# Attention phase rewritten: queries on partitions, one combined weight matrix, the first head's exponentials scaled on GpSimd

## The chip, the core and the metric

The kernel runs on one core of one Trainium2 chip. Its time is the device time of one execution in microseconds (us). The core's engines run side by side, each through a program of its own in order, and wait for each other by semaphores: TensorE (PE; its weight loads are shown apart as PEld), VectorE (DVE), ScalarE (ACT), GpSimd (POOL) and SyncE (SP), which here only issues transfers.

## What is computed

The input x is 8 batches of 1024 tokens of width 128. A block of mixture-of-experts (FFN1), an attention block, and a second one of experts (FFN2) follow each other, each on the layer norm of its input:

```python
x = x + 0.5 * ffn(layernorm(x))
y = layernorm(x); x = x + attn(y)
x = x + 0.5 * ffn(layernorm(x))
# attn(x), b batches, s = 1024, d = 128
xn = rms(x, w_norm_in)
probs = softmax(silu(xn.mean(1) @ router_w1) @ router_w2 + b2); p_medium, p_full = probs[:, 1], probs[:, 2]
ssm_out = ema over the tokens of xn, state = lam * state + (1 - lam) * xt
a1 = softmax(q1 k1^T / sqrt(32)); a2 = softmax(q2 k2^T / sqrt(32))   # q, k, v: xn @ [128, 32]
slr_out = ((a1 - slr_lam * a2) @ v) @ slr_wo
mixed = ssm_out + (p_medium + p_full) * slr_out        # last token: + p_full * landmark attention
out = x + rms(concat([mixed, xn]) @ mix_w, w_norm_out)
out = out + 0.1 * bus(out.mean(1))                     # three small matrices, one vector per batch
```

## The kernel before

The first expert phase (`moe_phase`, first=True) ends with a gather: SP loads two copies of each token's expert output from DRAM, eight token tiles (one batch) at a time (`sp_both`, L581), GpSimd adds the two (L585), VectorE adds them to x (`dve_both`) and takes the layer norm's statistics. `attention_constants` then splits and folds the weights, and `norm_phase` takes both norms' roots for all 64 tiles at once.

`attention_phase` works batch by batch. While a batch goes through 16 units of its second pass, the next batch's preparation and the previous batch's end stand between the units, by hand, in `pe_turn`, `act_turn`, `dve_turn` and `pool_turn`; `over_batches` runs these turns in pairs of batches in a loop. For each batch:

- Preparation: ScalarE normalizes (`act_y`, L1233, and `act_xn`, L1240), TensorE transposes, ScalarE copies the transposed tile and a rounded part of it (`act_xT`, L1189 and L1193; VectorE takes the rest), four projections of three matmuls per half give the two heads' Q and K (`pe_proj`, with VectorE's L1259), then values and router sums (`pe_v_r1`, from L1120) and the scan of the moving average (L1274).
- First pass: 16 times the scores of 128 queries against 1024 keys, only for the largest (`pe_p1`, L1165; `dve_p1`, L1334). The maxima are turned into one more row of Q (`pe_row`, `act_row`).
- Second pass: transposed scores, keys on partitions, 512 queries in the free axis (`pe_st`, L1348), exponentials of 1024 columns (`act_ex`, L1356), and the product with the values, which carry a column of ones for the sums (`pe_pv`, L1365). VectorE copies the result (`dve_ct`).
- End: a base, moving average times mixA plus xn times mixB, computed earlier (`pe_base`), plus both heads' products with a block matrix `Wc` of 258 columns, divided by their sums on VectorE (`pe_mix`, L1383; `dve_mix`, L1398 and on); squares on ScalarE, a power on GpSimd (L1414), the output scaling (L1419), the residual on GpSimd (`pool_x`, L1454), the bus (`pe_bus`, from L1429) and the last add with the next layer norm's statistics (`dve_x`, L1461 and L1472).

## Time and profile before

| | |
|---|---|
| time, median of 3 runs | 1876.76 us (1875.77 to 1889.45) |
| the profiled execution | 1876.12 us |
| its span | 1874.2 us |
| PE busy | 1488.1 us (79%) |
| PE weight loads | 975.0 us (52%) |
| DVE busy | 1156.9 us (62%) |
| ACT busy | 849.7 us (45%) |
| POOL busy | 663.6 us (35%) |

The span runs from the first to the last instruction of the profiled execution; busy shares are averages over three phases with different limits, so they are to be read stage by stage. "Granted clock" is the share of TensorE's full speed (2.4 GHz) that the chip gave it in a stretch. The row "L1365 PE MATMUL at_psC<-at_Ex,a_V" reads: line 1365 of the kernel, on TensorE, writes `at_psC` from `at_Ex` and `a_V`; "at_" are buffers of the attention phase, "a_" constants and Q, K, V.

### The profile page before, as it was taken

The page shows a single profiled execution, that of the slowest core. Times are in us where ns is not written, and L with a number is a line of the kernel's source. Part 1 is how long each engine was busy: PE and PEld are TensorE (multiplying, and loading weights), DVE is VectorE, ACT ScalarE, POOL GpSimd, SP SyncE. Part 2 cuts the span into 40 slices and gives each one's busy share as a digit, 9 for nine tenths or more (in the row PEclk, how much of TensorE's full clock was granted, in tenths as well). Part 3 has the DMA queues.
Part 4 walks back from the last instruction along what each step waited for, and adds up shares of the span by engine and source line. Part 5 has one row for each costly group of instructions (what it writes and reads, how often), then busy time and mean ns, then how long its engine had stood idle before and what let it go on. Part 6 is the DMA issues. An engine that isn't in the chain of part 4 may idle for free. (4 is left out here: it accounts for less than half of the span.)

```text
span 1874.2 us, 22502 instructions
## 1 busy us (share of the span) xinstructions
PE 1488.1 (79%) x6168; PEld 975.0 (52%) x6168; DVE 1156.9 (62%) x3200; ACT 849.7 (45%) x1751; POOL 663.6 (35%) x630
## 2 busy tenths in 40 slices
PE   2269998999902799999999999996319999899960
PEld 2257776777701444444544444442317777777750
DVE  7768886566554545666566666644637887566632
...
DMA packets 109414, 231.96 MB, mean 124 GB/s; under 512 B 15792, under 2 KB 65776, under 8 KB 98288
## 3 DMA queue, kind: packets, MB, share of 16 engines
...
q8 instruction: 45, 0.74, 0.2%
q14 instruction: 73, 0.60, 0.1%
q10 hardware_dynamic: 1088, 0.25, 0.1%
...
## 5 line engine op out<-in xcount | busy, mean ns | idle before, releaser
L563 POOL DMA_INDIRECT ytok<-ffn_ysb,ffn_rowid x312 | 312.0, 1000 | 322.6 <-ACT ffn_ysb L310 243.6
L508 DVE TENSOR_TENSOR ffn_hl<-ffn_h,ffn_hh 128x512 fp32r<-128x512 f32 x312 | 216.2, 693 | 166.1 <-ACT ffn_hh L296 164.0
L557 POOL DMA_INDIRECT xsort<-ffn_xnd,ffn_sidx x256 | 258.8, 1011 | 137.7 <-issue 77.1
L296 ACT ACTIVATE ffn_hh<-ffn_h 128x512 fp32r<-128x512 f32 x312 | 197.2, 632 | 227.8 <-DVE ffn_h L503 226.8
L1365 PE MATMUL at_psC<-at_Ex,a_V 128*33 128x512 f32 x512 | 266.1, 646 | 0.5 <-ACT at_Ex L1356 0.5
L503 DVE TENSOR_TENSOR ffn_h<-ffn_rg,ffn_psU 128x512 f32<-128x512 f32 x312 | 213.0, 683 | 70.8 <-PE ffn_psU L174 55.1
L289 ACT ACTIVATE ffn_rg<-ffn_psG 128x512 f32<-128x512 f32 x312 | 184.4, 591 | 71.9 <-PE ffn_psG L174 71.2
L1356 ACT ACTIVATE at_Ex<-at_psE 128x1024 f32<-128x1024 f32 x128 | 130.4, 1019 | 155.0 <-PE at_psE L1348 154.8
L1334 DVE TENSOR_REDUCE at_pmax<-at_psS 128x1 f32<-128x512 f32 x256 | 164.9, 685 | 49.7 <-PE at_psS L1165 48.2
L1414 POOL TENSOR_TENSOR at_rr<-at_ms,a_half 128x8 f32<-128x8 f32 x8 | 13.2, 1651 | 473.5 <-DVE at_ms L1410 473.5
L244 PE MATMUL ffn_psY<-ffn_hh,ffn_W 128*128 128x512 f32 x312 | 129.7, 416 | 13.4 <-ACT ffn_yTs L302 13.0
L172 PE MATMUL ffn_psG<-ffn_xsh,ffn_W 128*128 128x512 f32 x312 | 140.3, 450 | 0.0
L1165 PE MATMUL at_psS<-a_K,a_Q 96*128 96x512 f32 x256 | 121.0, 522 | 18.9 <-DVE at_pmax L1334 7.5
L173 PE MATMUL ffn_psG<-ffn_xsh,ffn_W 128*128 128x512 f32 x312 | 124.8, 400 | 0.0
L172 PE MATMUL ffn_psU<-ffn_xsh,ffn_W 128*128 128x512 f32 x312 | 124.6, 399 | 0.0
L174 PE MATMUL ffn_psU<-ffn_xsl,ffn_W 128*128 128x512 f32 x312 | 124.3, 398 | 0.0
L174 PE MATMUL ffn_psG<-ffn_xsl,ffn_W 128*128 128x512 f32 x312 | 123.9, 397 | 0.0
L173 PE MATMUL ffn_psU<-ffn_xsh,ffn_W 128*128 128x512 f32 x312 | 123.8, 397 | 0.0
L246 PE MATMUL ffn_psY<-ffn_hl,ffn_W 128*128 128x512 f32 x312 | 123.6, 396 | 0.0
L245 PE MATMUL ffn_psY<-ffn_hh,ffn_W 128*128 128x512 f32 x312 | 123.4, 396 | 0.0
L1365 PEld LDWEIGHTS at_psC<-at_Ex,a_V 128*33 128x33 f32 x512 | 49.2, 116 | 136.1 <-issue 123.6
L310 ACT ACTIVATE ffn_ysb<-ffn_psB,ffn_wgt 128x128 f32<-128x128 f32 x312 | 96.0, 365 | 6.0 <-PE ffn_psB L253 6.0
...
## 6 DMA issues: line engine op xcount, KB each, us to landing
...
ytok<-ffn_ysb,ffn_rowid POOLq DMA_INDIRECT x312, 3.3
...
```

What stands on the lines that cost most here:

```text
L172: nc.tensor.matmul(out, ah, bh, start=True, stop=False)
L173: nc.tensor.matmul(out, al, bh, start=False, stop=False)
L174: return nc.tensor.matmul(out, ah, bl, start=False, stop=True)
L289: nc.scalar.activation(rg[:, n % 2, :], psG[:, n % 2, 0:BLK], ACT.Relu).then_inc(relu_done, 1)
L296: nc.scalar.activation(hh[:, i % 2, f, :], h[:, n % 2, :], ACT.Copy).then_inc(hh_done, 1)
L503: nc.vector.tensor_tensor(h[:, n % 2, :], rg[:, n % 2, :], psU[:, n % 2, 0:BLK], ALU.mult).then_inc(hid_done, 1)
L508: nc.vector.tensor_tensor(hl[:, i % 2, f, :], h[:, n % 2, :], hh[:, i % 2, f, :].bitcast(F32), ALU.subtract).then_inc(hl_done, 1)
L557: pool.indirect_dma_start(xsort, bass.IndirectOffsetOnAxis(ap=sidx[:, t, r:r + 1], axis=0), xnd[:, ring(t), r, :], None).then_inc(scattere ...
L563: pool.indirect_dma_start(ytok, bass.IndirectOffsetOnAxis(ap=rowid[:, i, c:c + 1], axis=0), ysb[:, i % YR, c, :], None).then_inc(sent[i % ...
L1334: nc.vector.tensor_reduce(pmax[:, v, h:h + 1], psS[:, h, :], AX.X, ALU.max).then_inc(p1_done, 1)
L1356: nc.scalar.activation(Ex[:, u % 2, :], psE[:, u % 2, :], ACT.Exp, scale=SC).then_inc(ex_done, 1)
L1365: i = nc.tensor.matmul(psC[64 * m:64 * m + DH + 1, :], A["V1"][:, q, 2 * kp + j, :], Ex[:, u % 2, j * H:j * H + H], start=(kp == 0 and j = ...
```

## The change

The attention phase is written anew.

- The sum of the two copies, the statistics and the roots leave FFN1's end and `norm_phase` (which is gone) and are done per batch inside the attention phase, two batches ahead: SP loads (`sp_yy`), GpSimd adds twice (`pool_sum`), VectorE takes statistics (`dve_st`), GpSimd the roots as powers (`pool_roots`).
- Scores are computed once, for tiles of 128 queries (64 tiles), queries on partitions (`pe_s`). VectorE takes the negated row maxima (`dve_max`), ScalarE uses them as the exponential's bias and collects the row sums (`act_ex`). The coefficient of each head is its router weight over the sum (`dve_coef`). GpSimd multiplies the first head's exponentials by their coefficient (`pool_scale`), VectorE multiplies the second head's by theirs and adds the first's (`dve_pc`).
- The combined weights are transposed by eight TensorE transposes (`pe_pt`), copied by ScalarE (`act_pt`), and multiplied by the values once for both heads, two query tiles at a time (`pe_pv`, eight matmuls of 256 columns).
- The mix adds its three products in PSUM (`pe_mix`), with one folded 32x128 matrix `Wc`; VectorE copies the result (`dve_o`). The base buffers, the row of maxima and the ones column are gone. 1/sqrt(32) is folded into the projections' weights.
- Preparation becomes six steps (transposes; values, router sums and scan; four projections), placed behind tiles 0 to 5 of the batch before. The end of a finished batch stands behind tiles 2 to 7 of the next, its last add behind tile 0 of the one after. All 64 tiles are unrolled.

The diff, cut to its core:

```diff
         def dve_both(dve, k):
             dve.wait_ge(yy_done, k + 1)
             nc.vector.tensor_tensor(x_of(k), x_of(k), both(k)[:, 0, :, :], ALU.add).then_inc(x_done, 1)
-            if first:
-                dve.wait_ge(x_done, k + 1)
-                for t in range(8 * k, 8 * k + 8):
-                    i = nc.vector.bn_stats(bst[:, t, :], X[:, t, :])
-                i.then_inc(st_done, 1)
-                dve.wait_ge(st_done, k + 1)
-                for t in range(8 * k, 8 * k + 8):
...
-def norm_phase(nc, tag, persist, T, inner):
...
+        def sp_yy(sp, b):
+            if b >= 2:
+                sp.wait_ge(xc_done, b - 1)
+            for r in (0, 1):
+                rows = ytok[r * T:r * T + T, :].rearrange("(t p) d -> p t d", p=P)[:, b * TT:b * TT + TT, :]
+                sp.dma_start(yy[:, b % 2, r, :, :], rows).then_inc(yy_in[b % 2], 16)
+        def pool_sum(pool, b):
+            pool.wait_ge(yy_in[b % 2], 32 * (b // 2 + 1))
+            nc.gpsimd.tensor_tensor(yy[:, b % 2, 0, :, :], yy[:, b % 2, 0, :, :], yy[:, b % 2, 1, :, :],
+                                    ALU.add).then_inc(yy_done, 1)
+            pool.wait_ge(yy_done, b + 1)
+            nc.gpsimd.tensor_tensor(x_of(b), x_of(b), yy[:, b % 2, 0, :, :], ALU.add).then_inc(xc_done, 1)
+        def dve_st(dve, b):
+            dve.wait_ge(xc_done, b + 1)
...
-        def pe_p1(pe, b, q, v):
...
-            for h in (0, 1):
-                if v > 0:
-                    pe.wait_ge(p1_done, 2 * (UNITS * b + v) + h - 1)
-                nc.tensor.matmul(psS[:, h, :], A["Q"][0:R, q, m, tile_cols(t)], A["K"][0:R, q, m, half(h)],
-                                 start=True, stop=True).then_inc(p1_ready, 1)
...
+        def pool_roots(pool, b):
...
+            pool.wait_ge(st_done, b + 1)
+            if b >= 2:
+                pool.wait_ge(xn_done, 2 * b - 2)
...
+            link(nc.gpsimd.tensor_tensor(tmp[:, :], rstd[:, q, :], rstd[:, q, :], ALU.mult))
+            link(nc.gpsimd.tensor_tensor(tmp[:, :], tmp[:, :], var, ALU.mult))
+            link(nc.gpsimd.tensor_scalar(tmp[:, :], tmp[:, :], FP32_EPS, None, ALU.add))
+            link(nc.gpsimd.tensor_tensor(rmsin[:, q, :], tmp[:, :], A["half"][:, :], ALU.pow))
...
+        def psS_free(pe, b, step):
+            if step == 0:
+                pe.wait_ge(xTh_done, 2 * b + 2)
+            elif step == 1:
+                pe.wait_ge(v_done, b + 1)
+                pe.wait_ge(r1_copied, b + 1)
+            else:
+                pe.wait_ge(proj_done, 8 * b + 2 * (step - 1))
...
-        def dve_p1(dve, b, v):
...
-            for h in (0, 1):
-                dve.wait_ge(p1_ready, n + h + 1)
-                nc.vector.tensor_reduce(pmax[:, v, h:h + 1], psS[:, h, :], AX.X, ALU.max).then_inc(p1_done, 1)
...
+        def pe_s(pe, n):
+            b, t, q = n // TT, n % TT, n // TT % 2
+            for m in (0, 1):
+                if n >= 1:
+                    pe.wait_ge(ex_done[m], n)
+                if t == 0:
+                    pe.wait_ge(proj_done, 8 * b + 8)
+                for h in (0, 1):
+                    i = nc.tensor.matmul(psE[:, m, half(h)], A["Q"][0:R, q, m, tile_cols(t)], A["K"][0:R, q, m, half(h)],
+                                         start=True, stop=True)
+                i.then_inc(s_ready[m], 1)
+        def dve_max(dve, n, m):
+            dve.wait_ge(s_ready[m], n + 1)
+            nc.vector.tensor_reduce(nmax[:, n % 2, m:m + 1], psE[:, m, :], AX.X, ALU.max, negate=True).then_inc(max_done[m], 1)
+        def act_ex(act, n, m):
+            act.wait_ge(max_done[m], n + 1)
+            if n >= 2:
+                act.wait_ge(pc_done, n - 1)
+                if m == 1:
+                    act.wait_ge(pt_ready, n - 1)
+            nc.scalar.activation(Ex[:, n % 2, m, :], psE[:, m, :], ACT.Exp, bias=nmax[:, n % 2, m:m + 1],
+                                 accum_out=esum[:, n % 2, m:m + 1]).then_inc(ex_done[m], 1)
...
+        def dve_coef(dve, n):
+            dve.wait_ge(ex_done[0], n + 1)
+            dve.wait_ge(ex_done[1], n + 1)
+            nc.vector.reciprocal(rec[:, :], esum[:, n % 2, :]).then_inc(rec_done, 1)
+            dve.wait_ge(rec_done, n + 1)
+            dve.wait_ge(pl_done, n // TT + 1)
+            nc.vector.tensor_tensor(coef[:, n % 2, :], rec[:, :], pl[:, n // TT % 2, :], ALU.mult).then_inc(coef_done, 1)
...
+        def pool_scale(pool, n):
+            pool.wait_ge(coef_done, n + 1)
+            nc.gpsimd.tensor_scalar(Ex[:, n % 2, 0, :], Ex[:, n % 2, 0, :], coef[:, n % 2, 0:1], None,
+                                    ALU.mult).then_inc(sc_done, 1)
+        def dve_pc(dve, n):
+            dve.wait_ge(sc_done, n + 1)
+            dve.wait_ge(coef_done, n + 1)
+            nc.vector.scalar_tensor_tensor(out=Ex[:, n % 2, 1, :], in0=Ex[:, n % 2, 1, :], scalar=coef[:, n % 2, 1:2],
+                                           in1=Ex[:, n % 2, 0, :], op0=ALU.mult, op1=ALU.add).then_inc(pc_done, 1)
+        def pe_pt(pe, n):
+            pe.wait_ge(pc_done, n + 1)
+            for k in range(TT):
+                i = nc.tensor.transpose(psS[:, k // 4, tile_cols(k % 4)], Ex[:, n % 2, 1, tile_cols(k)], ident[:, :])
+            i.then_inc(pt_ready, 1)
+        def act_pt(act, n):
+            pair = n // 2
+            act.wait_ge(pt_ready, n + 1)
+            if pair >= 2:
+                act.wait_ge(pv_ready, pair - 1)
+            nc.scalar.activation(PT[:, pair % 2, :, tile_cols(n % 2)], psS[:, :, :].rearrange("p h (k c) -> p (h k) c", c=P),
+                                 ACT.Copy).then_inc(pt_done, 1)
+        def pe_pv(pe, pair):
+            q = pair // PR % 2
+            pe.wait_ge(pt_done, 2 * pair + 2)
+            pe.wait_ge(v_done, pair // PR + 1)
+            if pair >= 1:
+                pe.wait_ge(ct_done, pair)
+            for k in range(TT):
+                i = nc.tensor.matmul(psC[0:DH, 0:2 * P], A["V"][:, q, k, :], PT[:, pair % 2, k, :], start=k == 0, stop=k == TT - 1)
+            i.then_inc(pv_ready, 1)
...
+        def dve_ct(dve, pair):
+            dve.wait_ge(pv_ready, pair + 1)
+            if pair >= 2:
+                dve.wait_ge(mix_ready, pair - 1)
+            nc.vector.tensor_copy(CT[:, pair % 2, :], psC[0:DH, 0:2 * P]).then_inc(ct_done, 1)
...
+        def pe_mix(pe, pair):
+            b, q, p = pair // PR, pair // PR % 2, pair % PR
...
+                k, out = tile_cols(2 * p + j), psM[:, tile_cols(j)]
+                nc.tensor.matmul(out, ssmT[:, b % 3, k], A["mixA"][:, :], start=True, stop=False)
+                nc.tensor.matmul(out, xnT[:, b % 3, k], A["mixB"][:, :], start=False, stop=False)
+                i = nc.tensor.matmul(out, CT[:, pair % 2, tile_cols(j)], A["Wc"][:, :], start=False, stop=True)
+            i.then_inc(mix_ready, 1)
...
+        def dve_o(dve, pair):
+            q, p = pair // PR % 2, pair % PR
+            dve.wait_ge(mix_ready, pair + 1)
+            nc.vector.tensor_copy(O[:, q, 2 * p:2 * p + 2, :].rearrange("p t d -> p (t d)"), psM[:, 0:2 * P]).then_inc(o_done, 1)
...
+        def dve_x(dve, b):
+            dve.wait_ge(xa_done, b + 1)
+            dve.wait_ge(bus_ready, 4 * b + 4)
+            nc.vector.tensor_tensor(x_of(b), O[:, b % 2, :, :], psM[:, 0:D].unsqueeze(1).broadcast_to((P, TT, D)),
+                                    ALU.add).then_inc(xf_done, 1)
...
+            pe_s(pe, 0)
+            for n in range(NT):
+                b, t = n // TT, n % TT
+                if n + 1 < NT:
+                    pe_s(pe, n + 1)
+                if b + 1 < BATCH and 1 <= t <= STEPS:
+                    psS_free(pe, b + 1, t - 1)
+                elif n >= 1:
+                    pe.wait_ge(pt_done, n)
+                else:
+                    psS_free(pe, 0, STEPS - 1)
+                pe_pt(pe, n)
+                if t % 2 == 0 and n >= 2:
+                    pe_pv(pe, n // 2 - 1)
+                if b + 1 < BATCH and t < STEPS:
+                    pe.wait_ge(pt_done, n + 1)
+                    pe_step(pe, b + 1, t)
+                if t % 2 == 1 and n >= 3:
+                    pe_mix(pe, (n - 3) // 2)
+                if b >= 1 and t in (4, 5, 6, 7):
+                    pe_bus(pe, b - 1, t - 4)
...
+            for n in range(NT):
+                b, t = n // TT, n % TT
+                if n + 1 < NT:
+                    act_ex(act, n + 1, 0)
+                    act_ex(act, n + 1, 1)
+                act_pt(act, n)
+                if b + 1 < BATCH and t < STEPS:
+                    act_step(act, b + 1, t)
+                if t % 2 == 1 and n >= 3:
+                    act_sq(act, (n - 3) // 2)
+                if b + 2 < BATCH and t == 5:
+                    act_y(act, b + 2)
+                if b + 2 < BATCH and t == 6:
+                    act_xn(act, b + 2)
...
+                if n + 1 < NT:
+                    dve_max(dve, n + 1, 0)
+                    dve_max(dve, n + 1, 1)
+                    dve_coef(dve, n + 1)
+                if t % 2 == 0 and n >= 2:
+                    dve_ct(dve, n // 2 - 1)
+                if n + 1 < NT:
+                    dve_pc(dve, n + 1)
+                if b + 1 < BATCH and t < STEPS:
+                    dve_step(dve, b + 1, t)
+                if t % 2 == 1 and n >= 3:
+                    dve_o(dve, (n - 3) // 2)
+                if b + 2 < BATCH and t == 2:
+                    dve_st(dve, b + 2)
+                if b >= 1:
+                    if t == 2:
+                        dve_ms(dve, b - 1)
+                    if t == 3:
+                        dve_o2(dve, b - 1)
+                    if t in (4, 5, 6):
+                        dve_bus(dve, b - 1, t - 4)
+                if b >= 2 and t == 0:
+                    dve_x(dve, b - 2)
+                    dve_xst(dve, b - 2)
+            end = NT // 2 - 1
+            dve_x(dve, BATCH - 2)
+            dve_xst(dve, BATCH - 2)
...
+            for n in range(NT):
+                b, t = n // TT, n % TT
+                if n + 1 < NT:
+                    pool_scale(pool, n + 1)
+                if b + 2 < BATCH and t == 0:
+                    pool_sum(pool, b + 2)
+                if b >= 1 and t == 2:
+                    pool_rr(pool, b - 1)
+                if b + 2 < BATCH and t == 3:
+                    pool_roots(pool, b + 2)
+                if b >= 1 and t == 5:
+                    pool_x(pool, b - 1)
+                if b + 2 < BATCH and t == 6:
+                    pool_xr(pool, b + 2)
```

The next fences show the order on three engines around tiles 3 to 5 of a batch, far inside the loop. Names: `at_psE` scores, `at_Ex` exponentials, `at_psS` the bank of transposes and preparation steps, `at_PT` transposed weights, `at_psC` the product with the values, `at_projh` a projection's rounded part, `at_O` the block's output.

VectorE before, between two units of the loop in which the first pass of the next batch runs:

```order
L1441 ISA
L1443 TENSOR_SCALAR at_busc<-at_psM,at_ybus 128x1
L1333 ISA
L1334 TENSOR_REDUCE at_pmax<-at_psS 128x1
L1333 REGISTER_ALU
L1334 TENSOR_REDUCE at_pmax<-at_psS 128x1
```

VectorE after, from the maxima taken at tile 4 (those of tile 5) to the bus product behind the step:

```order
L1254 TENSOR_REDUCE at_nmax<-at_psE 128x1 x2
L1268 RECIPROCAL at_rec<-at_esum 128x2
L1271 TENSOR_TENSOR at_coef<-at_rec,at_pl 128x2
L1312 COPY at_CT<-at_psC 32x256
L1281 SCALAR_TENSOR_TENSOR at_Ex<-at_Ex,at_coef 128x1024
L1173 SCALAR_TENSOR_TENSOR a_Q<-at_projh,a_sgnQ,at_psS 96x512 x2
L1386 TENSOR_SCALAR at_busc<-at_psM,at_ysum 128x1
```

The first pass's maxima stood among other work, with nothing but the next one behind them; now each pair of maxima is followed by the coefficients and the weighted sum of the same tile, and a step of the coming batch comes only behind that.

TensorE before, one unit in which a projection of the next batch stands:

```order
L1348 MATMUL at_psE<-a_Q,a_K 128x512 x2
L1365 MATMUL at_psC<-at_Ex,a_V 33x512 x2
L1382 REGISTER_ALU
L1383 MATMUL at_psM<-a_Wc,at_CT 128x258
L1110 REGISTER_ALU
L1113 MATMUL at_psS<-at_xnTh,a_wpH 128x512
L1114 MATMUL at_psS<-at_xnTh,a_wpL 128x512
L1115 MATMUL at_psS<-at_xnTl,a_wpH 128x512
```

TensorE after, tile 4 of a batch:

```order
L1248 MATMUL at_psE<-a_K,a_Q 128x512 x4
L1287 MATMUL at_psS<-ident,at_Ex 128x128 x8
L1305 MATMUL at_psC<-at_PT,a_V 32x256 x8
L1132 MATMUL at_psS<-at_xnTh,a_wpH 128x512
L1133 MATMUL at_psS<-at_xnTh,a_wpL 128x512
L1134 MATMUL at_psS<-at_xnTl,a_wpH 128x512
...
L1368 MATMUL at_psM<-a_ones,at_O 128x1 x8
L1248 MATMUL at_psE<-a_K,a_Q 128x512 x4
```

Before, transposed scores alternate with the product with the values of the unit before, then comes the preparation; now a tile has scores of the next tile, eight transposes of the combined weights, the product for a pair of tiles, a preparation step, the bus sums, and only then the scores of the tile after.

GpSimd after, from tile 4 of a batch to tile 0 of the next:

```order
L1275 TENSOR_SCALAR at_Ex<-at_Ex,at_coef 128x1024 x2
L1396 TENSOR_TENSOR at_O<-X,at_O 128x1024
L1275 TENSOR_SCALAR at_Ex<-at_Ex,at_coef 128x1024
L1082 TENSOR_TENSOR X<-X,at_Y 128x1024
L1275 TENSOR_SCALAR at_Ex<-at_Ex,at_coef 128x1024 x2
L1019 TENSOR_TENSOR at_yy<-at_yy 128x1024
L1022 TENSOR_TENSOR X<-X,at_yy 128x1024
```

GpSimd, which before had three operations per batch, now has one scaling per tile, and its adds of 1024 columns (output, residual, and the two of the load) stand behind a scaling and ahead of the next one.

## Rows read from the trace of the kernel before

**Rows 1.** Timeline, region's edges: start us, us, engine, line, out<-in, count [idle before<-releaser].

```profile
528.01 25.97 SPq L581 DMA_DIRECT2D ffn_ysb<-ytok  x16
...
534.42 2.34 POOL L585 TENSOR_TENSOR ffn_ysb<-ffn_ysb 128x1024 f32<-128x1024 f32 x1 [7.79 <-DMA ffn_ysb<-ytok]
...
538.03 2.34 POOL L585 TENSOR_TENSOR ffn_ysb<-ffn_ysb 128x1024 f32<-128x1024 f32 x1 [1.27 <-DMA ffn_ysb<-ytok]
...
571.82 0.27 DVE L952 MEMSET a_Wc<- 128x258 f32 x1 [6.31 <-PEq L1713]
...
578.49 0.20 DVE L895 TENSOR_SCALAR at_v<-stats 128x64 f32<-128x64 f32 x1 [0.74 <-PEq L911]
...
586.83 3.18 ACT L1233 ACTIVATE at_Y<-X,at_yscale 128x128 f32<-128x128 f32 x8 [4.43 <-DVE at_yscale L1224]
...
594.44 0.69 ACT L1193 ACTIVATE at_xnTh<-at_psS,a_w_in 128x512 fp32r<-128x512 f32 x1
...
660.08 1.02 ACT L1356 ACTIVATE at_Ex<-at_psE 128x1024 f32<-128x1024 f32 x1
...
1301.23 2.19 DVE L1419 SCALAR_TENSOR_TENSOR at_O<-at_O,at_rr,a_w_out 128x128 f32<-128x128 f32 x8 [1.76 <-POOL at_rr L1414]
...
1314.14 0.64 DVE L1472 BATCH_NORM_AGGREGATE at_mv<-at_bst 128x2 f32<-128x6 f32 x8
```

**Rows 2.** Windows: stretch, us, PE, PEld, DVE, ACT, POOL busy, clock, DMA, GB/s.

```profile
917.00:1004.00 87.00, 84.36 (x297) 41.16 (x297) 54.17 (x144) 36.64 (x76) 6.33 (x3) 0.90 0.00 1
```

**Rows 3.** Groups by line and form: busy us, mean ns of one, idle before.

```profile
L1365 PE MATMUL at_psC<-at_Ex,a_V 128*33 128x512 f32 x512 | 266.1, 646 | 0.5 <-ACT at_Ex L1356 0.5
...
L1356 ACT ACTIVATE at_Ex<-at_psE 128x1024 f32<-128x1024 f32 x128 | 130.4, 1019 | 155.0 <-PE at_psE L1348 154.8
...
L1259 DVE SCALAR_TENSOR_TENSOR a_K<-at_projh,a_sgnK,at_psS 96x512 fp32r<-96x512 f32 x32 | 23.2, 744 | 8.3 <-ACT at_projh L1199 8.3
...
L1454 POOL TENSOR_TENSOR at_O<-X,at_O 128x1024 f32<-128x1024 f32 x8 | 18.9, 2359 | 82.3 <-PE at_psM L1429 47.8 <-issue 22.9 <-ACT at_Y L1233 11.5
...
L1274 DVE TENSOR_TENSOR_SCAN at_ssmT<-a_lambdas,at_ema_in 128x1024 f32<-128x1024 f32 x8 | 18.3, 2292 | 0.3
...
L1414 POOL TENSOR_TENSOR at_rr<-at_ms,a_half 128x8 f32<-128x8 f32 x8 | 13.2, 1651 | 473.5 <-DVE at_ms L1410 473.5
...
L1398 DVE RECIPROCAL at_rec<-at_psM 128x2 f32<-128x2 f32 x64 | 10.8, 168 | 74.2 <-PE at_psM L1383 74.1
...
L1461 DVE TENSOR_TENSOR at_O<-at_O,at_psM 128x1024 f32<-128x1024 f32 x8 | 9.8, 1221 | 3.1 <-PE at_psM L1437 3.0
...
L945 POOL MEMSET a_mpad<- 128x1552 f32 x1 | 1.4, 1391 | 9.8 <-POOLq L1713 9.8
...
L840 POOL TENSOR_SCALAR_AFFINE_SELECT ffn_tri<-ffn_tri 128x128 f32<-128x128 f32 x2 | 0.6, 292 | 0.1
```

**Rows 4.** Timeline in a steady batch, TensorE and one VectorE copy.

```profile
924.54 1.87 PE L1120 MATMUL at_psS<-a_wv,at_xnT 128*128 128x32 f32 x16
...
930.24 0.16 DVE L1286 COPY at_ysum<-at_psS 128x1 f32<-128x1 f32 x1 [2.71 <-PE at_psS L1127]
...
943.16 3.62 PE L1365 MATMUL at_psC<-at_Ex,a_V 128*33 128x512 f32 x4
...
949.33 1.91 PE L1365 MATMUL at_psC<-at_Ex,a_V 128*33 128x512 f32 x4
...
951.16 1.95 PE L1429 MATMUL at_psM<-a_ones,at_O 128*128 128x1 f32 x16
```

**Rows 5.** Windows with the granted clock: at the front's projections, first pass, loop.

```profile
595.00:599.00 4.00, 2.93 (x6) 1.82 (x6) 1.44 (x2) 0.85 (x3) 0.00 (x0) 0.50 0.00 0
599.00:604.00 5.00, 4.02 (x12) 2.10 (x12) 2.97 (x4) 2.52 (x5) 0.00 (x0) 0.96 0.00 0
...
620.00:645.00 25.00, 22.01 (x35) 9.46 (x35) 20.79 (x35) 0.00 (x0) 0.00 (x0) 0.50 0.00 1
...
943.00:947.00 4.00, 4.00 (x6) 0.83 (x6) 3.56 (x12) 0.44 (x1) 0.00 (x0) 0.50 0.00 0
```

892 lines of the change are left out of this document (312 added, 580 removed).

## The prediction

> **What bounds the kernel now.** I read the windows view by stage first, then the chain of waits, then the groups by line. The two expert stages are not touched, so all that can change lies between the last scatter of the first one (528.01) and the last statistics before the second (1314.14 + 0.64 = 1314.8): 786.8 us of the span of 1874.2 [rows 1]. In its steady part one batch takes 87.0 us, TensorE is busy in 84.4 of them at a granted clock of 0.90, VectorE in 54 and ScalarE in 37 [rows 2]. So TensorE bounds the loop, and its work is there to be cut. The costliest single group is the product of exponentials and values, 512 records with a mean of 646 ns in L1365 [rows 3]; besides, every score is computed a second time (L1165) only for the row maxima that VectorE takes (L1334). Ahead of the loop, the first scores' exponential comes at 660.08, 132 us after the stretch begins, and the first split input of the projections at 595.1 [rows 1]: for 67 us nothing of the attention reaches TensorE.
>
> **What the change removes and adds.** Scores are computed once, not twice; 64 row tiles of 128 queries are worked one after the other, and each tile passes through all engines in one chain. The sum against the span has three pieces: a front, the loop over tiles, a tail.
>
> *Front.* Block end and constants stay (gaps of 6.3 and 6.7 us, from 571.82 and 578.49 [rows 1]); then the two norm roots and the sum over all tokens go, and only batch 0 is loaded. From 528.0: 6.2 + 6.7, first load 6.4 (528.01 to 534.42), two GpSimd adds of 2.34 with a gap 4.8 [rows 1], statistics 2.4 (aggregation 0.64 [rows 1], the eight passes ahead of it 1.8 by estimate), eight small GpSimd operations of which two are powers of 1.65 each [rows 3], est. 4.8, Y to split inputs 8.3 (586.83 to 595.1 [rows 1]) plus 1.0 for a third ScalarE copy, router step 5.7 from its first matmul to the vector copies [rows 4] plus an estimated 1.85 for a chain of small VectorE steps and 2.3 of scan [rows 3], four projection steps of an estimated 4.6, first scores to weighted exponentials with Y of batch 1 and its GpSimd add in the way, an estimated 13. That is 82.2: the loop begins at 610, where the old one had its first exponential at 660.08.
>
> *One tile of the loop.* VectorE does, in program order, the two row maxima of the next tile, the two coefficients, then the weighted sum, and it waits inside that list for ScalarE (exponentials) and for GpSimd (the scaling). Two maxima over 1024 columns: 1.22 (as the 1024-column add of L1461) and 1.14 for the one right behind it, an estimate; the second exponential 1.02 (L1356) and an estimated 0.20 for the accumulator's read behind it; reciprocal and product 0.36 (L1398); GpSimd's scaling P; the weighted sum 1.28, chosen between that add and twice the 744 ns that this operation takes for 512 columns (L1259); handovers, an estimated 0.17 in all [rows 3]. That is 5.4 + P. Nothing hides any of it, since the next maxima stand behind the weighted sum in VectorE's queue.
>
> GpSimd's scaling P is in no row. One-tensor work on GpSimd: a memset of 1552 columns takes 1.39, so 0.92 for 1024; the affine select, which reads and writes a tile, takes 0.29 for 128 columns, about 1.6 for 1024. A two-tensor add of 1024 takes 2.36 [rows 3]. I take 1.3, between the two that move at most one tensor in; the ends are 0.92 and 2.36. The tile then takes 6.7, eight of them 53.6. (The Trainium skill, GPSIMD Engine Reference, Engine selection, calls one-input work on GpSimd roughly line-rate against twice VectorE's time for two inputs, and its section Elementwise gives 1.03 cycles per element: P would be an estimated 1.0 by it, and the sum some 12 us lower. No row here shows that operation.)
>
> *What stands between the tiles.* In six of eight tiles VectorE next does a step for the coming batch, behind TensorE and ScalarE, and none of that fills the gaps above, since it stands after the weighted sum. At TensorE's full clock, beyond 6.7: position 0, split inputs behind two rounds of three ScalarE copies, then the finished batch's residual add and statistics (1.22 + 2.3), 7.0; position 1, the router sums cannot start before ScalarE's copy of the transposed tile at 4.6, take 5.7 and are followed by 1.85 + 2.3 of VectorE and a copy, 8.2; position 2, router softmax, two projections of 0.74, statistics 2.3, 5.5; position 3, two projections, copy, the eight scalings by the output norm 2.2, 5.2; positions 4 and 5, projections, and the next scores queued on TensorE behind the bus sums (1.95 [rows 4]), 2.7 and 2.8; position 6, Y of 3.2 on ScalarE ahead of the exponentials, 1.8; position 7, a copy and a bus product ahead of the scores, 1.5. Sum 34.7, so a batch takes 88.3.
>
> *TensorE's clock.* At half clock the same work is longer: four records of L1365 took 3.62 at 943.16 and 1.91 at 949.33 [rows 4], with 0.50 granted at the first [rows 5]; the second took half as long. Eight products of 256 columns per pair of tiles are then 7.2 instead of 3.8, and on even positions TensorE does them ahead of the step's matmuls and of the next scores, which VectorE waits for. Following each position with the half-clock rows gives 111. Which level holds? It was 0.50 at 595, 0.96 behind that, under back-to-back projection matmuls, and again 0.50 through 620 to 645, where pairs of matmuls waited for VectorE's reductions [rows 5]. That is 1.2 against 2.4 GHz. The new loop waits for VectorE in every tile but has dense bursts of 4 to 9 us on even ones, so I expect both levels, and take a third of the way: 88.3 + 8 = 96.3 per batch.
>
> *Loop and tail.* Batch 0 has no finished batch behind it (-9), batch 1 none at position 0 (-3.5), batch 6 loads none (-4), batch 7 has no steps (61 in all): 7 x 96.3 + 44.5 = 718. From the last weighted sum, by estimates: transposes 1.5, copy 1.05, products 5.3, copy 0.5, mix 2.0, copy 0.45, squares and power 2.9; then from the output scaling at 1301.23 to the end as now, 13.6 less a 0.7 copy: 27. The region: 82.2 + 718 + 27 = 827 against 786.8, so +40. The span becomes 1914.6, and with the 1.9 that lie around the span (1876.12 - 1874.2) the time is 1916.5. The profiled execution is 0.6 under the median of the three runs. So 50 us gained ahead of the loop and about 8 in the tail are more than spent in the loop: the bound moves from TensorE's throughput to a chain through four engines.
>
> **Rivals.**
>
> *TensorE stays at full clock* (the other side). The batch is 88.3, the last 57, region 767, time 1856. It decides at 90.4 per batch, where the two kernels are equal. For it: the steady loop of before keeps 0.90 [rows 2], and the new one runs the same projections and sums in it. Against it: 620 to 645 [rows 5]. With P at 0.92 as well it is 1841.
>
> *GpSimd's bulk adds hold up VectorE.* Behind the scaling GpSimd's queue has the load's adds (position 0), the output add (5) and the residual add (6), each 2.36, and they start as soon as the scaling ends, when VectorE wants to read its two inputs. If they exclude each other, positions 5 and 6 lose 2.35 each and position 0 about 1: +36 over the kernel, 1953. For it: the add at 538.03 starts 1.27 after the one of 534.42 ended, about the length of VectorE's two-input add (1.22, L1461 [rows 3]), which runs in between; against it, its row names the DMA as what it waited for, and 1 MB in the 3.61 from one to the next is 290 GB/s, a rate that loads can set [rows 1]. The Trainium skill (SBUF — State Buffer, two separate sides) says that the port pair shared by VectorE and GpSimd is locked for a whole instruction when VectorE reads two SBUF inputs; by that rule this rival holds.
>
> *TensorE falls to half clock for good.* 111 per batch, time 2024. It decides above 100, where the slower half of my bounds begins.
>
> *GpSimd's scaling costs what its add costs*, P = 2.36: 1.06 more on the some 45 tiles whose end VectorE sets, +47, 1964. At P = 0.92 it is 15 less, 1901.
>
> That the change doesn't do what it says (old pass kept, or TensorE still the bound) I exclude from the order of instructions: the second score pass is gone on TensorE.
>
> **How the numbers follow.** The forecast, both clock levels mixed, 92 to 100 per batch: 0.40, of which 0.15 lie within 1% (below 93 per batch). Full clock 0.25, of which 0.18 more than 1% faster. Exclusion on the port 0.15, half clock 0.10, slow scaling 0.10. About 1% (1857 to 1895) is what a measurement of this kernel can tell from no change. Faster 0.18, same 0.22, slower 0.60. The range for 8 in 10 runs from 1845 (full clock, quick scaling) to 2010 (nearly all at half clock, or two of the slow rivals together); the forecast's own is 1885 to 1945.
>
> **What would show it.** Between 528 and the first 1024-column exponential about 75 us, not 132; per batch 92 to 100 us, with VectorE waiting in each tile for ScalarE, then for GpSimd's scaling of 0.9 to 1.6; TensorE's busy share well under the old 0.97 with a granted clock between 0.6 and 0.9 in the loop; on even positions the maxima wait for scores, on position 1 the vector copies wait 3 us or more for the router sums. A batch under 90, or scores ready ahead of every maximum at 1.00, would make the forecast wrong on the fast side; a clock of 0.5, a scaling over 2 us or a weighted sum that waits 2 us behind GpSimd's adds, on the slow side.

## The result, and the profile after

The changed kernel takes 2025.97 us (median of 4, 2023.58 to 2027.77) against 1880.43 us before: 1.077 times as long, 95% interval 1.072 to 1.081. It is slower, as forecast, but by 145 us and not by 40, and outside the range of 1845 to 2010. The profiled execution took 2025.67 us with a span of 2023.9, 109.3 above the forecast span of 1914.6.

The page of the changed kernel: span, busy time by engine, and the costliest groups of the attention phase (line, engine, operation, out<-in, count, busy us, mean ns of one, idle time ahead and what ended it).

```profile
span 2023.9 us, 22305 instructions
...
PE 1441.3 (71%) x6294; PEld 1091.3 (54%) x6294; DVE 1187.5 (59%) x2924; ACT 913.6 (45%) x1907; POOL 916.2 (45%) x764
...
L1275 POOL TENSOR_SCALAR at_Ex<-at_Ex,at_coef 128x1024 f32<-128x1024 f32 x64 | 182.0, 2844 | 482.6 <-DVE at_coef L1271 482.6
...
L1281 DVE SCALAR_TENSOR_TENSOR at_Ex<-at_Ex,at_coef 128x1024 f32<-128x1024 f32 x64 | 120.3, 1879 | 121.3 <-POOL at_Ex L1275 121.2
L1254 DVE TENSOR_REDUCE at_nmax<-at_psE 128x1 f32<-128x1024 f32 x128 | 150.1, 1214 | 22.1 <-PE at_psE L1248 22.1
```

Two rows stand out. GpSimd's scaling (L1275) takes 2.84 us, above both of its bounds, even above the two-tensor add of 2.36 [rows 3]. And the weighted sum (L1281) has a mean of 1.88 where 1.28 was taken. VectorE waits 121 us for the scaling, but only 22 for scores.

Where the 109 us are: the edges of the three pieces, in the timeline of the changed kernel (start us, us, engine, line, operation, out<-in, count, idle before).

```profile
545.46 24.50 SPq L1015 DMA_DIRECT2D at_yy<-ytok  x8
...
604.39 1.11 ACT L1262 ACTIVATE at_Ex<-at_psE,at_nmax 128x1024 f32<-128x1024 f32 x1 [2.86 <-DVE at_nmax L1254]
...
609.88 2.34 POOL L1082 TENSOR_TENSOR X<-X,at_Y 128x1024 f32<-128x1024 f32 x1 [30.62 <-ACT at_Y L1067]
612.20 2.86 POOL L1275 TENSOR_SCALAR at_Ex<-at_Ex,at_coef 128x1024 f32<-128x1024 f32 x1
615.09 1.29 DVE L1281 SCALAR_TENSOR_TENSOR at_Ex<-at_Ex,at_coef 128x1024 f32<-128x1024 f32 x1 [7.89 <-POOL at_Ex L1275]
...
1432.13 1.28 DVE L1281 SCALAR_TENSOR_TENSOR at_Ex<-at_Ex,at_coef 128x1024 f32<-128x1024 f32 x1 [0.33 <-POOL at_Ex L1275]
...
1462.11 0.64 DVE L1411 BATCH_NORM_AGGREGATE stats<-at_bst 128x2 f32<-128x6 f32 x8
```

The front runs from 528.0 to the end of the first weighted sum at 616.4: 88.4 us, 6.2 over the forecast 82.2: the first load starts 4.6 later than summed, and from the first scores (602.4) to the weighted exponentials it is 14.0 where 13 were taken, with GpSimd's residual add in both. The loop runs to 1433.4: 817 us against 718. The tail takes 29.3 against 27. So 99 of the 109 us are in the loop.

One steady batch of 109.5 us of the changed kernel, cut at the ends of its weighted sums, the first two without a step, then steps 0 to 5 (stretch, us, PE, PEld, DVE, ACT, POOL busy, granted clock, DMA share, GB/s); it answers to [rows 2].

```profile
921.70:930.40 8.70, 4.53 (x20) 3.60 (x20) 4.08 (x7) 3.25 (x5) 2.84 (x1) 0.56 0.00 1
930.40:942.90 12.50, 10.39 (x42) 6.75 (x42) 6.56 (x8) 6.92 (x16) 6.16 (x3) 0.76 0.00 0
942.90:958.00 15.10, 5.75 (x26) 5.29 (x27) 10.68 (x26) 4.03 (x7) 5.08 (x2) 0.51 0.25 71
958.00:975.40 17.40, 17.06 (x69) 12.40 (x68) 8.84 (x22) 4.89 (x13) 2.84 (x1) 0.64 0.00 0
975.40:988.90 13.50, 5.14 (x20) 3.43 (x20) 8.63 (x34) 5.03 (x10) 5.73 (x3) 0.70 0.00 0
988.90:1005.00 16.10, 15.89 (x67) 11.69 (x68) 8.37 (x20) 5.72 (x12) 7.40 (x9) 0.72 0.01 2
1005.00:1016.70 11.70, 6.97 (x30) 5.05 (x28) 7.35 (x9) 4.43 (x7) 5.16 (x2) 0.85 0.00 0
1016.70:1031.20 14.50, 10.31 (x36) 6.28 (x36) 8.19 (x12) 9.20 (x25) 5.17 (x2) 0.76 0.00 1
```

The engines take turns. TensorE is full in the tiles that hold the router step and the second projection (17.06 of 17.40, 15.89 of 16.10), and idle for most of the tiles ahead of them (5.75 of 15.10, 5.14 of 13.50), while VectorE works there and waits in the full ones. Over the batch TensorE is busy in 76 of 109.5 us, where it was in 84 of 87 [rows 2]. The clock goes between 0.51 and 0.85 from tile to tile.

How a tile runs, in the timeline of the changed kernel:

```profile
925.48 0.17 DVE L1268 RECIPROCAL at_rec<-at_esum 128x2 f32<-128x2 f32 x1 [1.34 <-ACT at_Ex L1262]
...
926.21 2.84 POOL L1275 TENSOR_SCALAR at_Ex<-at_Ex,at_coef 128x1024 f32<-128x1024 f32 x1 [5.62 <-DVE at_coef L1271]
...
929.09 1.28 DVE L1281 SCALAR_TENSOR_TENSOR at_Ex<-at_Ex,at_coef 128x1024 f32<-128x1024 f32 x1 [2.98 <-POOL at_Ex L1275]
...
936.66 2.84 POOL L1275 TENSOR_SCALAR at_Ex<-at_Ex,at_coef 128x1024 f32<-128x1024 f32 x1 [7.61 <-DVE at_coef L1271]
...
939.33 0.41 DVE L1312 COPY at_CT<-at_psC 32x256 f32<-32x256 f32 x1 [2.76 <-PE at_psC L1305]
...
939.47 2.38 POOL L1019 TENSOR_TENSOR at_yy<-at_yy 128x1024 f32<-128x1024 f32 x1
...
939.67 3.26 DVE L1281 SCALAR_TENSOR_TENSOR at_Ex<-at_Ex,at_coef 128x1024 f32<-128x1024 f32 x1
```

In the first tile VectorE waits 1.34 for the exponentials and 2.98 for the scaling, and the sum takes 1.28: the chain as it was drawn, with a longer P. In the second the wait is put down to the copy of the product (L1312), which stands ahead of the sum in VectorE's queue: 2.76 for TensorE, in the same time as the scaling's 2.84. And here GpSimd's add starts at 939.47, the sum 0.20 later, and the sum takes 3.26. Behind it, VectorE's split of the transposed tile (a subtraction of two SBUF tensors of 512 columns, L1189) starts at 942.86, beside the load's second add, and takes 2.83; in the kernel before the split took 0.69 each time.

### The profile page after: what moved, and what is told of

It is laid out like the page before. It is cut to its first block and busy times, and to the rows that moved or that the text cites. A ratio compares the mean times of both kernels' runs of the same rounds, so it can differ in the third digit from the quotient of the medians.

```text
span 2023.9 us, 22305 instructions
## 1 busy us (share of the span) xinstructions
PE 1441.3 (71%) x6294; PEld 1091.3 (54%) x6294; DVE 1187.5 (59%) x2924; ACT 913.6 (45%) x1907; POOL 916.2 (45%) x764
## 5 line engine op out<-in xcount | busy, mean ns | idle before, releaser
L1275 POOL TENSOR_SCALAR at_Ex<-at_Ex,at_coef 128x1024 f32<-128x1024 f32 x64 | 182.0, 2844 | 482.6 <-DVE at_coef L1271 482.6
L557 POOL DMA_INDIRECT xsort<-ffn_xnd,ffn_sidx x256 | 263.9, 1031 | 137.5 <-issue 77.4
L1262 ACT ACTIVATE at_Ex<-at_psE,at_nmax 128x1024 f32<-128x1024 f32 x128 | 142.3, 1112 | 207.3 <-DVE at_nmax L1254 207.3
L1281 DVE SCALAR_TENSOR_TENSOR at_Ex<-at_Ex,at_coef 128x1024 f32<-128x1024 f32 x64 | 120.3, 1879 | 121.3 <-POOL at_Ex L1275 121.2
L1254 DVE TENSOR_REDUCE at_nmax<-at_psE 128x1 f32<-128x1024 f32 x128 | 150.1, 1214 | 22.1 <-PE at_psE L1248 22.1
L1287 PE MATMUL at_psS<-ident,at_Ex 128*128 128x128 f32 x512 | 103.4, 370 | 64.5 <-DVE at_Ex L1281 42.6
L1305 PE MATMUL at_psC<-at_PT,a_V 128*32 128x256 f32 x512 | 139.7, 434 | 0.0
L1287 PEld LDWEIGHTS at_psS<-ident,at_Ex 128*128 128x128 f32 x512 | 88.0, 195 | 88.6 <-issue 55.4
```

The costliest lines, as they stand in the source:

```text
L557: pool.indirect_dma_start(xsort, bass.IndirectOffsetOnAxis(ap=sidx[:, t, r:r + 1], axis=0), xnd[:, ring(t), r, :], None).then_inc(scattere ...
L1254: nc.vector.tensor_reduce(nmax[:, n % 2, m:m + 1], psE[:, m, :], AX.X, ALU.max, negate=True).then_inc(max_done[m], 1)
L1275: nc.gpsimd.tensor_scalar(Ex[:, n % 2, 0, :], Ex[:, n % 2, 0, :], coef[:, n % 2, 0:1], None, ALU.mult).then_inc(sc_done, 1)
L1287: i = nc.tensor.transpose(psS[:, k // 4, tile_cols(k % 4)], Ex[:, n % 2, 1, tile_cols(k)], ident[:, :])
```

## The experiments

Three explanations had to be told apart: the scaling's length, the exclusion of VectorE and GpSimd, and TensorE with its low clock. A fourth, the order of the queues, came out of the first four runs. Times are medians of four runs; the kernel before took 1878 to 1884 us beside them.

**Half the scaling** (e1_half):

```diff
-nc.gpsimd.tensor_scalar(Ex[:, n % 2, 0, :], Ex[:, n % 2, 0, :], coef[:, n % 2, 0:1], None,
+nc.gpsimd.tensor_scalar(Ex[:, n % 2, 0, 0:H], Ex[:, n % 2, 0, 0:H], coef[:, n % 2, 0:1], None,
```

> GpSimd scales only the first 512 of the 1024 columns of the first head's exponentials; the other half stays unscaled, so part of the computation is left out. Theory (the scaling stands in the chain of every tile): its 2.84 us become about 1.45, and the time falls by 1.4 for each of some 55 to 64 tiles, so by 75 to 90, to 1936 to 1951. Rival (TensorE's steps at a low clock set the tile, the scaling lies beside them): at most 20 us less. A fixed cost per GpSimd operation would show as a scaling well above 1.45.

1971.86 us, 54 less than the change. GpSimd's scalings in this run, minimum, median and maximum in ns:

```profile
L1275 POOL TENSOR_SCALAR at_Ex<-at_Ex,at_coef x64: 1562/1562/1575, 614.7 to 1377.6; 128x512 f32<-128x512 f32 x64
```

From 2.842 to 1.562 for 512 columns less: 2.5 ns per column and 0.28 fixed. The time fell by 1.28 on 42 tiles' worth (54.1 / 1.28), not on 55 to 64. So the scaling counts as if it stood in the chain of two tiles in three.

**Adds that wait for the weighted sum** (e2_guard):

```diff
                 if b + 2 < BATCH and t == 0:
+                    pool.wait_ge(pc_done, n + 2)
                     pool_sum(pool, b + 2)
...
                 if b >= 1 and t == 5:
+                    pool.wait_ge(pc_done, n + 2)
                     pool_x(pool, b - 1)
                 if b + 2 < BATCH and t == 6:
+                    pool.wait_ge(pc_done, n + 2)
                     pool_xr(pool, b + 2)
```

> GpSimd's large adds (load sum, output, residual) wait until the weighted sum of the tile before them has ended. Theory (VectorE's operation with two SBUF inputs and GpSimd's add exclude each other): the 20 weighted sums of 3.1 to 3.4 us become 1.28, worth 2.0 each, 41 in all; part of it comes back where the adds then meet VectorE's other two-input work behind the sum, so 1985 to 2005. Rival (those sums are long for another cause, such as their inputs or TensorE's reads): they stay at 3.1 or more and the time stays or rises with the later adds, 2020 to 2050.

1997.85 us, 28 less. The weighted sum and the split of the transposed tile in this run; the first row is by group from 700 to 1300 us, the second gives minimum, median and maximum in ns:

```profile
L1281 DVE SCALAR_TENSOR_TENSOR at_Ex<-at_Ex,at_coef 128x1024 f32<-128x1024 f32 x46 | 58.9, 1281 | 92.1 <-POOL at_Ex L1275 91.7
```

```profile
L1189 DVE TENSOR_TENSOR at_xnTl<-at_xnT,at_xnTh x16: 686/2023/2834, 570.0 to 1251.3; 128x512 fp32r<-128x512 f32 x16
```

All sums are back at 1.28, where the changed kernel had 64 x 0.595 = 38 us more. But the load's adds, which now come later, meet the split behind the sum more: its mean goes to 1.87, from 1.49 in the changed kernel and 0.69 in the kernel before. So 28 and not 41 were gained, and over the 16 splits some 19 us of the exclusion are still there. The exclusion is shown: the weighted sums are long where an add stands beside them and short where it does not. (The Trainium skill, SBUF — State Buffer, Who interferes with whom, says that a VectorE instruction with two SBUF inputs contends with a GpSimd instruction that reads SBUF and that the second to start is blocked; the trace agrees: a sum that starts 0.20 behind an add takes 3.26 and not 1.28.)

**Scaling on VectorE** (e3_vec), with the adds waiting:

```diff
-            pool.wait_ge(coef_done, n + 1)
-            nc.gpsimd.tensor_scalar(Ex[:, n % 2, 0, :], ...
+            dve.wait_ge(coef_done, n + 1)
+            nc.vector.tensor_scalar(Ex[:, n % 2, 0, :], ...
```

> As the kernel with the waiting adds, and the scaling of the first head is done by VectorE, right behind the coefficients, in place of GpSimd. Theory (the scaling's length is what the chain pays): 2.84 and two handovers become 0.6 to 1.25 on VectorE, 1.7 to 2.3 less for each of 64 tiles, 110 to 150 under the kernel with the waiting adds: 1840 to 1890. Rival (TensorE and its clock bound the loop): not more than 40 under it, above 1945.

**No scaling** (e4_diag), with the adds waiting: transposing is a product with a diagonal matrix that holds the first head's coefficient.

```diff
+            nc.vector.tensor_scalar(diag[:, n % 2, :], ident[:, :], rec[:, 0:1], pl[:, n // TT % 2, 1:2], ...
...
-                i = nc.tensor.transpose(psS[:, k // 4, tile_cols(k % 4)], Ex[:, n % 2, 1, tile_cols(k)], ident[:, :])
+                i = nc.tensor.matmul(psS[:, k // 4, tile_cols(k % 4)], Ex[:, n % 2, 1, tile_cols(k)], diag[:, n % 2, :], ...
```

> No scaling pass at all: VectorE forms the second head's exponentials times the ratio of the coefficients minus the first head's, and TensorE's transposes become products with a diagonal matrix that holds the first head's coefficient (128 columns, built on VectorE while it waits for the second exponential). Adds wait as above. Theory (chain): 2.84 plus handovers go from each tile, 64 x 3 = 190 under the kernel with the waiting adds, given back 0.8 per tile by longer transposes only where TensorE sets the end: 1790 to 1850, under the kernel before. Rival (TensorE bounds once the chain is short): above 1880, with TensorE busy over 0.9 of the loop.

1945.41 and 1919.58 us: 52 and 78 under the kernel with waiting adds, where 110 to 150 and 148 to 208 were expected. Both expectations missed. VectorE does the scaling in 0.75:

```profile
L1275 DVE TENSOR_SCALAR at_Ex<-at_Ex,at_coef 128x1024 f32<-128x1024 f32 x48 | 36.2, 754 | 1.9
```

and without any scaling the wait for the copy of the product, which had lain beside it, stays and grows, from 39.0 us between 700 and 1300 in the kernel with waiting adds to 63.8 in the kernel with the diagonal matrix:

```profile
L1316 DVE COPY at_CT<-at_psC 32x256 f32<-32x256 f32 x25 | 10.3, 411 | 63.8 <-PE at_psC L1309 63.6
```

So on even tiles TensorE's product had lain beside the scaling. In a steady batch of the kernel with the diagonal matrix TensorE is full in the tile of the router step, which takes 21.8 us there (21.60 busy) against 17.4 in the changed kernel.

**The copy behind the sum** (e5_ct), on the kernel with the diagonal matrix: `dve_ct` moves behind `dve_pc`.

> As the kernel with the diagonal product, but VectorE copies the product with the values behind the weighted sum, not ahead of it. Theory (on every second tile the weighted sum waited for that copy, and the copy for TensorE's product, so this wait had hidden the scaling): the weighted sums of even positions come 2 to 4 us earlier, and if they set what follows, the time falls by 40 to 70, to 1850 to 1880. Rival (the next scores stand behind the product and the step in TensorE's queue, so the earlier sum waits again for scores): 1905 to 1920, with the idle time of VectorE moved from the copy to the row maxima.

1922.90 us, 3 more: no gain, as the rival had it. VectorE waits elsewhere instead (between 700 and 1300 its idle time ahead of the projections' additions grows from 25 to 31 us and ahead of the split from 7 to 19, ahead of the maxima only from 15 to 19, and 48 stay ahead of the copy). What the next tile waits for stands elsewhere.

**The order of the queues** (e6_order with GpSimd's scaling, e7_order_diag with the diagonal matrix). TensorE does the scores of the tile after the next ahead of the step; VectorE takes maxima right behind the weighted sum, and the copy and the step behind the maxima; the adds wait in both:

```diff
                 if t % 2 == 0 and n >= 2:
                     pe_pv(pe, n // 2 - 1)
+                if n + 2 < NT:
+                    pe_s(pe, n + 2)
...
                 if n + 1 < NT:
-                    dve_max(dve, n + 1, 0)
-                    dve_max(dve, n + 1, 1)
                     dve_coef(dve, n + 1)
+                    dve_pc(dve, n + 1)
+                if n + 2 < NT:
+                    dve_max(dve, n + 2, 0)
+                    dve_max(dve, n + 2, 1)
                 if t % 2 == 0 and n >= 2:
                     dve_ct(dve, n // 2 - 1)
-                if n + 1 < NT:
-                    dve_pc(dve, n + 1)
...
+                act_pt(act, n)
-                if n + 1 < NT:
-                    act_ex(act, n + 1, 0)
-                    act_ex(act, n + 1, 1)
-                act_pt(act, n)
+                if n + 2 < NT:
+                    act_ex(act, n + 2, 0)
+                    act_ex(act, n + 2, 1)
```

> GpSimd scales as in the change, its adds wait as in the kernel with the waiting adds, and only the order is other: TensorE computes the scores of the tile after the next ahead of the preparation step, VectorE takes their maxima right behind the weighted sum, and does the step behind these maxima, while ScalarE makes the exponentials; the residual of batch 1 stands behind the first scaling on GpSimd. Theory (the steps stand in the chain because the next scores come behind them in TensorE's queue): the exponentials' 1.3 us per tile and 2 to 5 us on the positions with steps go, 15 to 25 per batch, to 1830 to 1900. Rival (the length of the scaling and the clock set the loop): within 25 of 1998.

> The same order together with the diagonal product in place of the scaling. Theory: VectorE's own work, about 63 us per batch, or TensorE's, about 75, sets the loop, so 75 to 85 per batch against 99: 1750 to 1820, under both kernels. Rival (clock): TensorE at about 0.7 sets it, 95 or more per batch, 1890 to 1920.

1954.16 us, 44 under the kernel with waiting adds, and 1904.96 (1893.26 to 1909.18), 15 under the one with the diagonal matrix. Both are less than expected; the second lies where its rival, TensorE's clock, had put it. And part of both is not the order of the scores: in this order the splits no longer meet an add (0.69 each, where they took 1.87 and 1.84), which is 18 to 19 us of VectorE's time. A reason, in the timeline of the second:

```profile
889.81 2.35 DVE L1255 TENSOR_REDUCE at_nmax<-at_psE 128x1 f32<-128x1024 f32 x2 [5.44 <-PE at_psE L1249]
```

On even tiles the scores now stood behind the product (4.36 us there) in TensorE's queue.

**More work for TensorE** (e8_warm), on the changed kernel: 4 and 8 small matmuls into an unused part of a bank, ahead of the transposes and of the step.

> The changed kernel with 12 more small matmuls per tile on TensorE, of the identity into a part of a bank that nothing reads, 4 ahead of the transposes and 8 ahead of the step, where TensorE waits. Theory of the prediction (the low clock makes the steps of even positions longer and so costs 8 us or more per batch): the granted clock in the loop rises from 0.69 to 0.9 or more and the time falls by 50 to 100, to 1925 to 1975. Rival (other engines' work sets the tiles, TensorE only waits for them): the clock rises and the time stays within 20 of 2026, or rises by up to 60 with the matmuls' own length.

2056.35 us, 30 more. The two tiles of a steady batch in which TensorE was full, in this run:

```profile
963.90:981.00 17.10, 17.10 (x78) 12.73 (x79) 8.70 (x20) 4.70 (x12) 2.85 (x1) 0.67 0.00 0
...
996.00:1012.10 16.10, 15.91 (x68) 11.32 (x69) 8.34 (x19) 4.54 (x10) 7.39 (x9) 0.70 0.01 2
```

The mean clock from 700 to 1300 rose from 0.68 to 0.83, but not in these two tiles (0.67 and 0.70 against 0.64 and 0.72), which took 17.1 and 16.1 as before; the others ran at 0.76 to 1.00. The tile without a step took 8.6 at 1.00, where it took 8.7 at 0.56; taken together, the six tiles in which TensorE waits grew by 4 us with the added matmuls, as the rival had it. So a higher clock where TensorE waits brought nothing that shows beside the cost of the matmuls, and the run leaves open what it is worth in the two full tiles.

**Less work for TensorE** (e13_short), on the changed kernel: it does only one of the three matmuls of each projection and one of the three products of the mix, and leaves out the rest.

> The changed kernel with only the first of the three matmuls of each projection, and of the mix only the product with the folded matrix, so part of the computation is left out. This takes some 2.5 us per step of four and 2.8 per pair of tiles of TensorE's work at half clock, about 21 per batch, as much as the full clock would give back over the loop (76 busy at 0.69). Theory of the prediction (TensorE's length on the step positions is on the path, and with it the clock): most of it shows, 80 to 150 less, to 1875 to 1945. Rival (the path runs through VectorE, ScalarE and GpSimd, TensorE's matmuls fit into their waits): 0 to 40 less, 1985 to 2026.

1990.95 us, 35 less, inside its rival's range. The estimate of 21 us of TensorE per batch was too high: a steady batch has 63.8 us of it against 76.0, and the clock from 700 to 1300 fell to 0.63. Of these 12 us, 4 came back per batch (105.7 against 109.5), 3 of them in the tile with the second projection (13.0 against 16.1); the other tiles stayed within 0.7. So what was left out had been on the path there, and hardly elsewhere. For the clock itself, two rows of the changed kernel's tail show one product of the mix at either level:

```profile
1435.92 0.80 PE L1328 MATMUL at_psM<-a_mixA,at_ssmT 128*128 128x128 f32 x2
...
1445.54 0.49 PE L1328 MATMUL at_psM<-a_mixA,at_ssmT 128*128 128x128 f32 x2
```

From start to end a mix takes 3.8 us at the low level and 2.2 at the high one, scores 2.1 and 1.1; these two stand in both full tiles, and half a projection in one, which is 6 us per batch by estimate, transposes and product left aside. No run here held the clock at 1.00 in those tiles, so the 6 stays an estimate.

**Scores ahead of the product** (e9_early), on the reordered kernel with the diagonal matrix: `pe_s(pe, n + 2)` moves from behind `pe_pv` to ahead of it.

> As the kernel with the new order and the diagonal product, but TensorE does the scores of the tile after the next right behind the transposes, ahead of the product with the values (whose 3.6 to 4.4 us VectorE waited out four times per batch ahead of its maxima, 5.0 to 5.6 us each). Theory (what a tile costs is where the next scores stand in TensorE's queue): 10 to 15 us per batch less, to 1790 to 1840. Rival (the chain through the shared bank of transposes and steps, or TensorE's own work, sets the loop): the waits move to the step's results, and the time stays within 20 of 1905.

1828.72 us, 76 less from this swap alone, and 0.9725 times the kernel before (0.9695 to 0.9754): a version that beats both. Two batches of it:

```profile
764.40:849.70 85.30, 74.63 (x371) 56.96 (x371) 58.55 (x149) 43.77 (x94) 15.85 (x13) 0.82 0.05 13
849.70:935.10 85.40, 74.72 (x372) 57.03 (x371) 58.63 (x150) 43.88 (x94) 15.85 (x13) 0.82 0.05 13
```

85.4 per batch against 109.2, with about the same TensorE time (74.7 against 76): no longer in turns. Before the swap a batch took 95.6, as the clock rival of the reordered kernel had said; but the same work of TensorE fits into 85.4, so TensorE and its clock had not set it.

**The copy ahead of the exponentials** (e10_pt_first), on the changed kernel: `act_pt(act, n)` moves ahead of the next tile's two `act_ex`.

> The changed kernel with one swap on ScalarE: the copy of the transposed weights of a tile stands ahead of the next tile's two exponentials, not behind them. Theory (the step of the coming batch waits on TensorE for this copy, 75 us in all in the trace of the changed kernel, because the copy is queued behind exponentials that wait for VectorE's maxima): on the six positions with a step, TensorE starts it 2 to 4 us earlier and the next scores follow, 8 to 16 per batch, to 1920 to 1970. Rival (GpSimd's scaling and adds alone made the difference): within 15 of 2026, or slower where the exponentials now wait for late transposes.

2060.68 us, 35 more: a miss. In the changed kernel the step does wait for this copy, but ahead of the exponentials the copy itself waits; ScalarE's idle time ahead of it from 700 to 1300 goes from 0.0 to 127.7, and the exponentials of every tile come later:

```profile
L1295 ACT ACTIVATE at_PT<-at_psS 128x1024 f32<-128x1024 f32 x44 | 44.9, 1021 | 127.7 <-PE at_psS L1287 127.7
```

**The fast version with GpSimd's scaling** (e11_early_pool):

> As the fast version (new order, scores right behind the transposes, adds waiting), but with GpSimd's scaling and plain transposes in place of the diagonal product. Theory (with the order mended, little is left that hides the scaling): the 2.84 us stand between the coefficients and the weighted sum of each tile, 1.5 to 2.8 for each of 64, so 1925 to 2000, 100 or more above 1829. Rival (steps and TensorE hide it on most tiles, as in the original order, where taking it out gave 52 to 78 of 182): 1870 to 1900.

1921.67 us, 93 more than the fast version and just under the expected 1925. The scaling is now most of what VectorE waits for in a tile (700 to 1200 us):

```profile
L1281 DVE SCALAR_TENSOR_TENSOR at_Ex<-at_Ex,at_coef 128x1024 f32<-128x1024 f32 x42 | 54.0, 1285 | 131.7 <-POOL at_Ex L1275 131.7
L1312 DVE COPY at_CT<-at_psC 32x256 f32<-32x256 f32 x22 | 8.9, 406 | 7.2 <-PE at_psC L1305 7.1
```

But taking it out gives 93 and not 182: in the fast version VectorE waits 42 us for the copy of the product and 25 for scores in the same stretch, where this kernel has 7 and 0. This run also prices the order with the scaling kept: against the kernel with waiting adds (1997.85) the new order alone gives 76, no scaling alone gives 78, both together 169. And putting the scores ahead of the product is worth 33 with GpSimd's scaling (1954.16 to 1921.67), where it was worth 76 without it.

**The fast version with free adds** (e12_early_free):

> The fast version with GpSimd's adds set free: they no longer wait for a weighted sum, only for their data. Theory (a VectorE operation with two SBUF inputs and an add of GpSimd cannot run together): some adds now start beside weighted sums or the split of the transposed tile, which lengthen by up to 2.1 each, so 10 to 40 above 1829. Rival (no exclusion, or the adds fall between): within 8 of 1829.

1844.80 us, 16 more. The size was right, the place was not: weighted sums stayed at 1.28 and the split at 0.69. What lengthened is the building of the diagonal matrix, which reads one tensor only (128 columns; minimum, median and maximum):

```profile
L1274 DVE TENSOR_SCALAR at_diag<-ident,at_rec,at_pl x64: 339/346/2244, 606.2 to 1250.0; 128x128 f32<-128x128 f32 x64
```

```profile
927.12 2.37 POOL L1400 TENSOR_TENSOR at_O<-X,at_O 128x1024 f32<-128x1024 f32 x1 [14.20 <-PE at_psM L1372]
```

```profile
927.33 2.24 DVE L1274 TENSOR_SCALAR at_diag<-ident,at_rec,at_pl 128x128 f32<-128x128 f32 x1
```

It is long once per batch, 1.83 to 2.24; all 64 together take 36.8 us against 22.1 with waiting adds, which is 15 of the 16 us.

## Why the prediction was wrong

**The front and the tail** held: 88.4 and 29.3 against 82.2 and 27, and the first exponential came at 604, 76 us after 528 (75 forecast). Most of the 6.2 is the load, which started 4.6 late; GpSimd's residual add ahead of the first scaling was in the estimated 13, which came out as 14.0.

**The step that failed is the scaling's length, P.** It was taken as 1.3 between bounds of 0.92 and 2.36; it is 2.84. The bounds came from a memset, an affine select and a two-tensor add, on the thought that one tensor in cannot cost more than two. By the slope of the half scaling (42 tiles), the 1.54 too little is worth 65 us by estimate; 54 are measured for 1.28 of it. The rival that priced a slow scaling had the mechanism and 47 us, with P = 2.36 as its far end, and its 45 tiles are near the 42.

**The second is the exclusion.** It was put aside as a rival at 0.15 and 1953 us: 36 more, from 2.35 at positions 5 and 6 and 1 at position 0. The sums lengthened by 38 us in all, the splits, which that rival did not name, by 13, and letting the adds wait gave 28 back. The trace of before held more for this rival than the row of 538.03 [rows 1]. The adds of GpSimd from there to 556.06 each start within 0.02 us of the end of VectorE's two-input add, while its statistics, with one input, run beside them. And at the end of the attention phase one small VectorE operation stands beside GpSimd's output add and takes 0.82, where its other seven take 0.29:

```profile
1307.22 2.34 POOL L1454 TENSOR_TENSOR at_O<-X,at_O 128x1024 f32<-128x1024 f32 x1 [6.02 <-issue]
...
1308.82 0.82 DVE L1447 TENSOR_SCALAR at_pubb<-a_ones,at_psM 128x128 f32<-128x128 f32 x1 [0.68 <-PE at_psM L1435]
```

That is no test of the exclusion, but more for it than the forecast weighed.

65 and 28 make 93, near the 99 us that the loop is over its forecast, and the range, with 2010 for two slow rivals at once, was too low because the scaling's bound was. But they are two causes that were each shown alone, and their prices do not add up: with the adds waiting and the scaling at 0.75, below the 1.3, 81 came back in all, where the slope and the 28 would make 116. That the 93 come so near to the 99 is therefore no proof that the two are all.

**The sum over the tile is the third.** It counted P in every tile ("nothing hides any of it") and the steps between the tiles as 34.7, with 8 for the clock. The first was too much, the second too little. With the adds waiting and a scaling of 0.75 a steady batch takes 102.4, without any scaling 99.0, both above the forecast 96.3; the splits beside the adds are 2.3 to 2.5 of that. The chain of a tile, 5.4 + P, held: the seventh position, which has no step, took 8.7 against 5.4 + 2.84 = 8.2. That P counts in every tile did not hold: on three even tiles of four in a steady batch the copy of the product, ahead of the sum in VectorE's queue, waits 2.5 to 2.8 for TensorE (0.8 on the fourth), a wait that the sum over the tile left out. It lies beside the scaling there, and without the scaling it stays and TensorE's full tiles grow, so that taking the scaling out gave 78 and not 180. The wait of the vector copies for the router sums was there (3.89). That the maxima wait for scores on even positions was true but small, 22 us in all.

**The clock** was 0.68 in the loop, inside the forecast 0.6 to 0.9, and TensorE's busy share fell to 0.70. Both levels occur, as expected. The 8 us per batch that were put on it agree in size with the 6 estimated above, but no run settles it.

**The bound moved**, as forecast, from TensorE to a chain through four engines; the rivals of a steady full or half clock fell, since it varies within each batch. But the chain is not the price of the rewrite itself. The forecast took the queues' order as given and summed each tile by itself; the runs show that the order, in which the scores of the next tile stand behind the step and the product, costs 76 us with the scaling kept (part of it by way of the splits). With these scores early, the maxima ahead of the step, adds that wait, and no scaling pass, a batch takes 85.4 and the kernel 2.75% less than before.
